# Layer 1 attention: scores and weighted values as whole fp32 products instead of three products of split operands

## The chip, the cores and the metric

The kernel runs on one core of a Trainium2 chip. A core has TensorE (PE in the profile, its weight loads are PEld), VectorE (DVE), ScalarE (ACT), GpSimd (POOL) and SyncE (SP), which issues the DMA transfers. The time is device microseconds of one execution; the profile is of another execution of the same program, taken by the hardware profiler.

## The reference

Eight sequences of 128 rows with 512 channels go through two layers of cross-attention and feed-forward. The change is in the attention of layer 1:

```python
x = _rmsnorm(hidden_states, ln_weight)            # (8, 128, 512)
h_q = (x @ w_q.T).reshape(b, lq, 32, 128)         # queries, 32 heads of 128
h_k = (key_value_states @ w_k.T).reshape(b, lk, 32, 128)
h_v = (key_value_states @ w_v.T).reshape(b, lk, 32, 128)
score = jnp.einsum('bqhd,bkhd->bhqk', h_q, h_k) + position_bias[None]
score = jnp.where(m, score, -jnp.inf)
score = jax.nn.softmax(score, axis=-1)
score = jnp.where(m, score, 0.0)
attn = jnp.einsum('bhqk,bkhd->bqhd', score, h_v).reshape(b, lq, 32 * 128)
return hidden_states + attn @ w_out.T
```

Layer 0 is attention with rotary positions and shared keys and values, and both layers have a feed-forward block after the attention.

## The kernel before

**Numbers.** TensorE multiplies a "reduced" form of fp32 (fp32r) in one go. To keep fp32 accuracy an operand is split into hi (its rounded form) and lo (the rest), and a product is made of three: hi x hi, hi x lo, lo x hi (`PARTS`). A split costs two instructions: ScalarE copies the PSUM bank to hi, VectorE writes bank minus hi to lo (`evacuate` and `lows`, L733 and L1503). Layer 0's scores are the exception: `QT0` and `KT0` are whole fp32 tiles, multiplied as such (L1050).

**Loop.** Layer 1 runs 16 iterations of two heads each: `body(0)`, a loop over 1 to 14, and `body(15)`. `Layer.steps` writes out the order of one head as tokens, and all engines follow the same list, each doing its own part of a token; nothing is reordered at run time. K, Q and V are projections of 512 columns into one of four PSUM banks (`ring`), K and Q 12 matmuls each, V 24 of half the width. S is the scores of four sequences (u is the half), M adds mask and bias and takes the maximum, E the exponentials, N the sum's inverse and (on GpSimd, L1894) the normalising, T turns the probabilities, PV multiplies values by turned probabilities for two sequences, O is the output projection of one sequence (6 matmuls, L1025). I is a weight item: ScalarE makes its hi (L701), GpSimd its lo (L1883). C adds mask and position bias on GpSimd for the other head.

**Layer 1 scores.** For each sequence `scores` makes one matmul of 256 columns (Q hi against K hi and K lo, side by side) and one of 128 (Q lo against K hi), L1059 and L1061. The result lies in two shares, so `mask_and_max` adds twice (L1551, L1556) before the maximum (L1558). The shares of one half need both score banks, so the scores of u = 1 wait until the second add of u = 0 is done (`masked_ready`).

**Layer 1 PV.** `attend` does the same with values and turned probabilities (L1107, L1109). Its result is two shares too: ScalarE copies one out (L739), VectorE adds the other (L1528), ScalarE makes hi (L745), VectorE lo (L1535). The turned probabilities are split by L762 and L1586 before.

**Opening.** Ahead of the loop the last rows of the feed-forward are normalised (L1433 to L1462), the first K, Q and V units are projected, and the KV and QB weights are split, all in program order. The first scores wait until every opening unit's bank is freed. In the last iteration PV of head 0 comes late, followed by T, PV of head 1 and the eight O units, after which VectorE adds each output to the rows and takes their statistics (L1574, L1406) for the tail.

Of the kernel before, what the change touches and what calls it, by code (L numbers as in the profile page):

```python
# [11 lines left out]
B = 8  # L12
# [264 lines left out]
def xattn_ffn_kernel(nc, x, ctx_t, stream, mask0, mask1, cos_sin, ident_in, position_bias, ln_weight, b12, b3,  # L277
                     tail_wvd, tail_auxv, tail_wvu, tail_keys, tail_wr, tail_logrel, tail_cols, tail_scalars, out):
    es = ExitStack()
    with es:  # L280
# [12 lines left out]
        PVO_BOTH = sb("PVO", [128, 2, 5 * T], F32R)  # L293
# [7 lines left out]
        with ExitStack() as layer0_only:  # L301
            QT0 = layer0_only.enter_context(nc.sbuf_tensor("QT0", [128, T], F32))
            KT0 = layer0_only.enter_context(nc.sbuf_tensor("KT0", [128, T], F32))
        QT = [sb(f"QT_{p}", [128, T], F32R) for p in ("hi", "lo")]
        KT_BOTH = sb("KT", [128, 2, T], F32R)
        KT = [KT_BOTH[:, p, :] for p in range(2)]
# [72 lines left out]
        half_masked = sem("half_masked")  # L379
# [9 lines left out]
        share_in = sem("share_in")  # L389
        pv_ready = sem("pv_ready")  # L390
# [57 lines left out]
        def values(layer, part):  # L448
            return VO[part][:, 0:B * layer.v_cols].rearrange("p (b n) -> p b n", b=B)

        def destination(layer, unit):
            kind, j, u = unit
            if kind == "Q":
                return both(QT, lambda t: t[:, u * HALF:(u + 1) * HALF])
            if kind == "K":
                return both(KT, lambda t: t[:, u * HALF:(u + 1) * HALF])
            if kind == "V":
                return both(VO, lambda t: t[:, u * HALF:(u + 1) * HALF])
# [3 lines left out]
            return both(OT, lambda t: t[:, j, u * 2 * S:(u + 1) * 2 * S])  # L462

        def as_destination(layer, unit, bank):

            if layer.shared_kv and unit[0] == "PV":
                return bank[:].rearrange("p (b h q) -> p b h q", b=2, h=2)
            return bank[:]

        def turned_to(layer, j):  # L470

            return PT[j % 2 if layer.shared_kv else 0]
# [7 lines left out]
        def hi_count(layer, i, unit):  # L480

            base = 0 if layer is L0 else HI_L1
            if i is None:
                return base + (layer.first if layer is L0 else layer.opening).index(unit) + 1
            if layer is L0:
                return layer.count(i, ("K", "Q", "PV"), unit, len(layer.first))
            order = [t for t in layer.units[layer.kind(i)] if t[0] != "O"]
            return layer.before(i, base + len(layer.opening), ("K", "Q", "V", "PV")) + order.index(unit) + 1
# [104 lines left out]

        def share_sum(unit):

            return rows[:, unit[2] // 2, unit[2] % 2 * 2 * S:(unit[2] % 2 + 1) * 2 * S].rearrange("p (b q) -> p b q", b=2)

        def shares(i, unit):

            return ring[ring_bank(L1, i, unit)][:].rearrange("p (b e q) -> p b e q", b=2, e=2)  # L600
# [93 lines left out]
        def _(act):  # L694
# [40 lines left out]
            def share_copy(i, unit):  # L735


                act.wait_ge(ring_filled, ring_count(L1, i, unit))
                act.activation(share_sum(unit), shares(i, unit)[:, :, 0, :], ACT.Copy).then_inc(share_in, 1)  # L739

            def share_high(i, unit):

                act.wait_ge(ring_freed, ring_count(L1, i, unit))
                hi = destination(L1, unit)[0].rearrange("p (b q) -> p b q", b=2)
                act.activation(hi, share_sum(unit), ACT.Copy).then_inc(hi_done, 1)  # L745

# [12 lines left out]
            def turned_high(layer, i, j, u):  # L759

                act.wait_ge(t_filled, layer.soft(i, j, u))
                act.activation(turned_to(layer, j)[0][:, u, :], turned[u][:], ACT.Copy).then_inc(pt_hi, 1)  # L762

            def attention(layer):
# [8 lines left out]
                def body(i, last):  # L773
                    for unit in tokens_of(layer, i, last):
# [8 lines left out]
                        elif layer is L1 and unit[0] == "PV":  # L783
                            share_copy(i, unit)
                            if unit[2] % 2 == 1:
                                share_high(i, ("PV", unit[1], unit[2] - 1))
                                share_high(i, unit)
                        elif unit[0] in ("K", "Q", "PV") or layer is L1 and unit[0] == "V":
# [83 lines left out]
            evacuate(L1, None, L1.opening[0])  # L872
            evacuate(L1, None, L1.opening[1])
            early(L1, "QB", Y_RING + B)
            roots(2, 1)
            for unit in L1.opening[2:6]:
                evacuate(L1, None, unit)
            rows_high(2, range(4, B))
            for unit in L1.opening[6:]:
                evacuate(L1, None, unit)  # L880
# [98 lines left out]
        def _(pe):  # L979
# [37 lines left out]
            def output(layer, i, unit):  # L1017
# [5 lines left out]
                for h in range(2):  # L1023
                    for k, (a, e) in enumerate(PARTS):
                        mm = pe.matmul(bank[:], OT[a][:, h, b * S:(b + 1) * S], W["O"][e][:, h * D:(h + 1) * D],  # L1025
# [3 lines left out]
            def scores(layer, i, j, u):  # L1029
# [14 lines left out]
                if layer is L0:  # L1044
                    if not (j == 0 and layer.kind(i) == "first"):

                        pe.wait_ge(masked_ready, layer.soft(i, j, u) - 2)
                    for t in range(4):
                        at = (4 * u + t) * S
                        mm = pe.matmul(score[u][:, t * S:(t + 1) * S], QT0[:, at:at + S], KT0[:, at:at + S], start=True, stop=True)  # L1050
                    mm.then_inc(s_filled, 1)
                    return
                if u == 1:
# [1031 lines left out]
```

## Time and profile before

| | |
|---|---|
| median of 3 runs | 1611.06 us (1609.28 to 1612.76) |
| the profiled execution's own time | 1609.92 us |
| its span | 1608.1 us |
| PE busy in the span | 1567.0 us (97%) |
| DVE, ACT, POOL busy | 66%, 49%, 40% |
| mean granted TensorE clock | 0.995 |

Busy time of an engine is the union of its instructions. In a timeline row the first number is the start in us from the span's start, the second how long the row lasts. PE instructions overlap, so the price of one is the distance of its start to the next start, not its length.

### The profile page before, as it was taken

How to read it: one execution, taken by the hardware profiler on the slowest of the kernel's cores; microseconds unless marked ns; L12 is line 12 of the kernel's file. 1: busy time of each engine (PE TensorE's matmuls, PEld its weight loads, DVE VectorE, ACT ScalarE, POOL GpSimd, SP SyncE). 2: the span in 40 equal slices, each digit the busy share in tenths (PEclk: the TensorE clock that was granted, in tenths of full speed). 3: DMA queues.
4: the chain of work that ended last, by engine and by line, in shares of the span. 5: the costliest groups of instructions: out<-in, count | busy, mean ns of one | idle time of the engine just before them, and what ended most of it. 6: DMA issues, size and time to landing. Idle time of an engine off the chain costs nothing.

```text
span 1608.1 us, 25969 instructions
## 1 busy us (share of the span) xinstructions
PE 1567.0 (97%) x8793; PEld 1344.0 (84%) x8793; DVE 1066.9 (66%) x1848; ACT 783.0 (49%) x2076; POOL 639.2 (40%) x427
## 2 busy tenths in 40 slices
PE   5999999999999998999999999999999999999998
PEld 4788888888888886887888888888888888888884
DVE  7767667676767678886556555655565556555676
ACT  4656554464655454435444544454445444544444
POOL 3544444453544335644242424242424242424222
PEclk9999999999999999999999999999999999999999
DMA  5101011010101002102111111111111111111101
GB/s 197 40 27 53 29 37 39 26 47 19 51 26 40 26 13 73 46 6 76 40 46 38 45 38 46 37 46 38 46 37 46 38 47 36 45 39 48 34 1 53
DMA packets 27002, 68.89 MB, mean 43 GB/s; under 512 B 4211, under 2 KB 9781, under 8 KB 26965
## 3 DMA queue, kind: packets, MB, share of 16 engines
q1 hardware_dynamic: 26676, 68.22, 12.7%
q8 instruction: 21, 0.34, 0.1%
q10 hardware_dynamic: 288, 0.20, 0.0%
q14 instruction: 17, 0.13, 0.0%
HBM read 66.31 MB, written 2.10 MB: 43 GB/s over the span
## 4 chain that ended last, share of the span: by engine, by line
PE 57%; DVE 2%; issue 1%; ACT 1%; DVEq 0%; ACTq 0%
PE ring L998 22%; PE ring L1025 11%; PE ring L1013 10%; PE scores L1059 3%; PE ring L1107 2%; PE turned L1087 2%; PE ring L1280 1%; PE scores L1061 1%; PE ring L1109 1%; PE scores L1263 1%; PE ring L1263 1%; PE turned L1263 1%; PE ring L1304 0%; PE ring L1311 0%; DVE xT_lo L1422 0%
## 5 line engine op out<-in xcount | busy, mean ns | idle before, releaser
L751 ACT ACTIVATE probs<-probs,nmax 128x128 f32<-128x128 f32 x512 | 199.3, 391 | 315.8 <-DVE nmax L1558 274.1
L1025 PE MATMUL ring<-wO_hi,PVO 128*128 128x512 f32 x1024 | 333.9, 399 | 1.2 <-POOL wO_lo L1883 0.9
L1894 POOL TENSOR_TENSOR probs<-probs,rsum 128x512 f32<-128x512 f32 x128 | 133.2, 1041 | 462.0 <-DVE rsum L1568 431.3
L1025 PEld LDWEIGHTS ring<-wO_hi,PVO 128*128 128x128 f32 x1024 | 193.9, 189 | 49.7 <-issue 1.7
L1574 DVE TENSOR_TENSOR xs<-ring,xs 128x512 f32<-128x512 f32 x256 | 172.6, 687 | 90.0 <-PE ring L1025 88.0
L1025 PE MATMUL ring<-wO_lo,PVO 128*128 128x512 f32 x512 | 203.5, 397 | 0.0
L762 ACT ACTIVATE PVO<-turned 128x512 fp32r<-128x512 f32 x128 | 72.2, 590 | 178.0 <-PE turned L1087 178.0
L1013 PE MATMUL ring<-wKV_hi,cT_hi 128*128 128x256 f32 x512 | 146.1, 285 | 0.0
L1883 POOL TENSOR_TENSOR wO_lo<-raw,wO_hi 128x1024 fp32r<-128x1024 f32 x33 | 80.4, 2435 | 163.1 <-ACT wO_hi L701 163.1
L1013 PE MATMUL ring<-wKV_lo,cT_hi 128*128 128x256 f32 x512 | 142.3, 278 | 0.0
L1013 PE MATMUL ring<-wKV_hi,cT_lo 128*128 128x256 f32 x512 | 141.9, 277 | 0.0
L1889 POOL TENSOR_TENSOR rot<-rot,table 128x512 f32<-128x512 f32 x80 | 103.8, 1299 | 92.0 <-ACT rot L731 92.0
L1025 PEld LDWEIGHTS ring<-wO_lo,PVO 128*128 128x128 f32 x512 | 96.9, 189 | 21.5
L1503 DVE TENSOR_TENSOR PVO<-ring,PVO 128x512 fp32r<-128x512 f32 x128 | 84.7, 684 | 42.5 <-ACT PVO L733 40.9
L998 PE MATMUL ring<-xT_hi,wQA_hi 128*128 128x512 f32 x256 | 104.2, 407 | 3.3 <-DVE xT_lo L1422 3.3
L1883 POOL TENSOR_TENSOR wQB_lo<-raw,wQB_hi 128x1024 fp32r<-128x1024 f32 x26 | 63.5, 2442 | 106.4 <-ACT wQB_hi L701 106.4
L998 PE MATMUL ring<-xT_hi,wQB_hi 128*128 128x512 f32 x256 | 104.3, 407 | 0.0
L998 PE MATMUL ring<-xT_hi,wQA_lo 128*128 128x512 f32 x256 | 100.9, 394 | 0.0
L998 PE MATMUL ring<-xT_lo,wQA_hi 128*128 128x512 f32 x256 | 100.3, 392 | 0.0
L998 PE MATMUL ring<-xT_hi,wQB_lo 128*128 128x512 f32 x256 | 100.2, 391 | 0.0
L998 PE MATMUL ring<-xT_lo,wQB_hi 128*128 128x512 f32 x256 | 99.9, 390 | 0.0
L1013 PEld LDWEIGHTS ring<-wKV_lo,cT_hi 128*128 128x128 f32 x512 | 96.6, 189 | 0.0
(262 smaller groups left out, 3985.8 us busy)
## 6 DMA issues: line engine op xcount, KB each, us to landing
raw<-in_stream SPq DMA_DIRECT2D x111, 512.0 KB, 3.3
xs<-in_x SPq DMA_DIRECT2D x2, 1024.0 KB, 9.0
table<-in_position_bias SPq DMA_DIRECT2D x32, 64.0 KB, 1.7
out<-xs SPq DMA_DIRECT2D x8, 256.0 KB, 2.1
rot<-in_ctx_t SPq DMA_DIRECT2D x1, 512.0 KB, 7.6
prod<-in_ctx_t SPq DMA_DIRECT2D x1, 512.0 KB, 8.4
neg<-in_ctx_t SPq DMA_DIRECT2D x1, 512.0 KB, 8.8
raw<-in_ctx_t SPq DMA_DIRECT2D x1, 512.0 KB, 9.3
```

The costliest lines, as they stand in the source:

```text
L751: ins = act.activation(p, p, ACT.Exp, bias=nmax[:, u, t:t + 1], accum_out=ssum[:, u, t:t + 1])
L762: act.activation(turned_to(layer, j)[0][:, u, :], turned[u][:], ACT.Copy).then_inc(pt_hi, 1)
L998: mm = pe.matmul(bank[:], w[a][:, c, :], src[b][:, c, u * HALF:(u + 1) * HALF], start=(c == 0 and k == 0), stop=(c == C - 1 and k == 2))
L1013: mm = pe.matmul(bank[:, r * n:(r + 1) * n], cT[a][:, c, b * S:(b + 1) * S], w[e][:, c, :], start=(c == 0 and k == 0), stop=(c == C - 1 an ...
L1025: mm = pe.matmul(bank[:], OT[a][:, h, b * S:(b + 1) * S], W["O"][e][:, h * D:(h + 1) * D], start=(h == 0 and k == 0), stop=(h == 1 and k = ...
L1059: pe.matmul(score_both[:, t * 2 * S:(t + 1) * 2 * S].rearrange("p (e k) -> p e k", e=2), QT[0][:, at:at + S], KT_BOTH[:, :, at:at + S], st ...
L1263: mm = pe.matmul(x_bank(n)[:], w[a][:, c, :], xT[b][:, c, u * HALF:(u + 1) * HALF], start=(c == 0 and p == 0), stop=(c == C - 1 and p == 2))
L1503: dve.tensor_tensor(lo, bank, hi.bitcast(F32), ALU.subtract).then_inc(ring_freed, 1)
L1574: dve.tensor_tensor(xs[:, b, :], ring[ring_bank(layer, i, unit)][:], xs[:, b, :], ALU.add).then_inc(ring_freed, 1)
L1883: pool.tensor_tensor(dest_lo, raw[slot][:], dest_hi.bitcast(F32), ALU.subtract).then_inc(w_ready, 1)
L1889: pool.tensor_tensor(r, r, table[:, 1:2, :].to_broadcast([128, 4, HD]), ALU.mult).then_inc(rope_sin, 1)
L1894: pool.tensor_tensor(p, p, rsum[:, u, :].rearrange("p (b a) -> p b a", a=1).to_broadcast([128, 4, S]), ALU.mult).then_inc(p_ready, 1)
```

## The change

The split tiles of layer 1 (`QT` hi and lo, `KT` hi and lo, values and turned probabilities in `PVO`) become whole fp32 tiles: `QT`, `KT`, `V1`, `P1`. Layer 0 now uses the same `QT` and `KT`, and its instructions stay as they were. The attention output of layer 1 is still split, into `OT1`. Core of the diff:

```diff
+        V1 = sb("V1", [128, B, L1.v_cols])
+        P1 = sb("P1", [128, T])
+        OT1 = [sb(f"OT1_{p}", [128, 2, T], F32R) for p in ("hi", "lo")]
...
 # scores, both layers
-                if u == 1:
-                    pe.wait_ge(masked_ready, layer.soft(i, j, 0))
-                    pe.matmul(score_both[:, t * 2 * S:(t + 1) * 2 * S].rearrange("p (e k) -> p e k", e=2), QT[0][:, at:at + S],
-                              KT_BOTH[:, :, at:at + S], start=True, stop=False)
-                    mm = pe.matmul(score_both[:, (2 * t + 1) * S:(2 * t + 2) * S], QT[1][:, at:at + S], KT[0][:, at:at + S],
-                                   start=False, stop=True)
+                if not (layer is L0 and j == 0 and layer.kind(i) == "first"):
+                    pe.wait_ge(masked_ready, layer.soft(i, j, u) - 2)
+                    mm = pe.matmul(score[u][:, t * S:(t + 1) * S], QT[:, at:at + S], KT[:, at:at + S], start=True, stop=True)
...
 # attend (layer 1)
-                    pe.matmul(bank[:, t * 2 * S:(t + 1) * 2 * S].rearrange("p (e q) -> p e q", e=2), v[0][:, b, channels],
-                              PVO_BOTH[:, :, b * S:(b + 1) * S], start=True, stop=False)
-                    mm = pe.matmul(bank[:, (t * 2 + 1) * S:(t * 2 + 2) * S], v[1][:, b, channels],
-                                   PVO[0][:, b * S:(b + 1) * S], start=False, stop=True)
+                    mm = pe.matmul(bank[:, t * S:(t + 1) * S], V1[:, b, j * HD:(j + 1) * HD], P1[:, b * S:(b + 1) * S], start=True, stop=True)
...
 # VectorE: K, Q and V units of layer 1
+            def whole_operand(i, unit):
+                dve.wait_ge(ring_filled, ring_count(L1, i, unit))
+                dve.tensor_copy(whole(L1, unit), ring[ring_bank(L1, i, unit)][:]).then_inc(ring_freed, 1)
...
 # ScalarE: turned probabilities of layer 1
+                if layer is L1:
+                    act.activation(P1[:, u * HALF:(u + 1) * HALF], turned[u][:], ACT.Copy).then_inc(pt_ready, 1)
+                    return
...
 # mask_and_max: one add for both layers
-                dve.tensor_tensor(p4, s4[:, :, 0, :], add, ALU.add).then_inc(half_masked, 1)
-                dve.tensor_tensor(p4, s4[:, :, 1, :], p4, ALU.add).then_inc(masked_ready, 1)
+                dve.tensor_tensor(p4, score[u][:].rearrange("p (b k) -> p b k", b=4), add, ALU.add).then_inc(masked_ready, 1)
...
 # outputs (layer 1)
-                    pe.wait_ge(pv_ready, pv_count(i, ("PV", 1, b // 2)))
+                    pe.wait_ge(ring_freed, layer.ring(i, ("PV", 1, b // 2)))
```

Gone are ScalarE's copies of K, Q and V units, VectorE's `turned_low`, and the four share steps of PV, in place of which one `evacuate` (ScalarE, hi) and one `lows` (VectorE, lo) of 256 columns remain.

TensorE, scores of the second half of head 0 in the first iteration, before (the rows ahead and behind are K projections):

```order
L998 MATMUL ring<-cT_hi,wQB_lo 128x512
L1059 MATMUL scores<-KT,QT_hi 128x256 [waits masked_ready,ring_freed]
L1061 MATMUL scores<-KT,QT_lo 128x128
L1059 MATMUL scores<-KT,QT_hi 128x256
L1061 MATMUL scores<-KT,QT_lo 128x128
L1059 MATMUL scores<-KT,QT_hi 128x256
L1061 MATMUL scores<-KT,QT_lo 128x128
L1059 MATMUL scores<-KT,QT_hi 128x256
L1061 MATMUL scores<-KT,QT_lo 128x128
L998 MATMUL ring<-cT_hi,wQB_hi 128x512 [waits ring_freed]
```

and after:

```order
L968 MATMUL ring<-cT_hi,wQB_lo 128x512
L1019 MATMUL scores<-KT,QT 128x128 [waits masked_ready,ring_freed]
L1019 MATMUL scores<-KT,QT 128x128 x3
L968 MATMUL ring<-cT_hi,wQB_hi 128x512 [waits ring_freed]
L968 MATMUL ring<-cT_lo,wQB_hi 128x512
```

Eight matmuls, with 384 columns for each sequence, became four of 128 columns with fp32 operands. The wait on `masked_ready` now names a count two lower, the scores' own bank one head earlier.

ScalarE in the opening of layer 1, before, from the split of the KV weights to that of the last opening unit:

```order
L701 ACTIVATE wKV_hi<-raw 128x1024 [waits raw_in1,ring_filled]
L717 ACTIVATE xT_hi<-turned 128x4x128 [waits y_turned] x2
L717 ACTIVATE xT_hi<-scores 128x4x128 [waits y_turned] x2
L733 ACTIVATE KT<-ring 128x512 [waits ring_filled] x2
L701 ACTIVATE wQB_hi<-raw 128x1024 [waits raw_in0,ring_filled]
L707 ACTIVATE sd<-ve 128x4 [waits ln_var]
L710 ACTIVATE msq<-msq 128x4 [waits ln_ms]
L733 ACTIVATE QT_hi<-ring 128x512 [waits ring_filled]
L733 ACTIVATE PVO<-ring 128x512 [waits ring_filled] x3
L717 ACTIVATE xT_hi<-turned 128x4x128 [waits y_turned] x2
```

and after:

```order
L691 ACTIVATE wKV_hi<-raw 128x1024 [waits raw_in1,ring_filled]
L707 ACTIVATE xT_hi<-turned 128x4x128 [waits y_turned] x2
L707 ACTIVATE xT_hi<-scores 128x4x128 [waits y_turned] x2
L691 ACTIVATE wQB_hi<-raw 128x1024 [waits raw_in0,ring_filled]
L697 ACTIVATE sd<-ve 128x4 [waits ln_var]
L700 ACTIVATE msq<-msq 128x4 [waits ln_ms]
L707 ACTIVATE xT_hi<-turned 128x4x128 [waits y_turned] x2
```

The split of the QB weights no longer stands behind two copies of K units, which wait for TensorE.

VectorE in the last iteration, before, from the last three V units to the first output (L1574):

```order
L1503 TENSOR_TENSOR PVO<-ring,PVO 128x512 [waits hi_done] x3
L1528 TENSOR_TENSOR rows<-ring,rows 128x256 [waits share_in] x2
L1535 TENSOR_TENSOR PVO<-rows,PVO 128x256 [waits hi_done] x2
L1528 TENSOR_TENSOR rows<-ring,rows 128x256 [waits share_in] x2
L1535 TENSOR_TENSOR PVO<-rows,PVO 128x256 [waits hi_done] x2
L1586 TENSOR_TENSOR PVO<-turned,PVO 128x512 [waits pt_hi] x2
L1528 TENSOR_TENSOR rows<-ring,rows 128x256 [waits share_in] x2
L1535 TENSOR_TENSOR PVO<-rows,PVO 128x256 [waits hi_done] x2
L1528 TENSOR_TENSOR rows<-ring,rows 128x256 [waits share_in] x2
L1535 TENSOR_TENSOR PVO<-rows,PVO 128x256 [waits hi_done] x2
L1574 TENSOR_TENSOR xs<-ring,xs 128x512 [waits ring_filled]
```

and after:

```order
L1459 COPY V<-ring 128x512 [waits ring_filled] x3
L1454 TENSOR_TENSOR OT_lo<-ring,OT_hi 128x256 [waits hi_done] x8
L1506 TENSOR_TENSOR xs<-ring,xs 128x512 [waits ring_filled]
```

Two turned tiles' lo parts and eight share adds are gone from this stretch.

## Rows read from the trace of the kernel before

**Rows 1.** The page, part 1: busy time, share of the span and instructions
```profile
PE 1567.0 (97%) x8793; PEld 1344.0 (84%) x8793; DVE 1066.9 (66%) x1848; ACT 783.0 (49%) x2076; POOL 639.2 (40%) x427
```

**Rows 2.** Windows: length, busy us (instructions) by engine, PEclk, DMA share, GB/s
```profile
900.00:1500.00 600.00, 599.72 (x3578) 527.73 (x3577) 358.49 (x674) 275.06 (x767) 208.70 (x133) 1.00 0.12 41
744.50:748.50 4.00, 4.00 (x12) 3.10 (x11) 2.87 (x6) 2.72 (x14) 1.04 (x1) 0.57 0.01 2
1550.50:1557.00 6.50, 6.49 (x23) 5.84 (x24) 3.84 (x10) 4.46 (x10) 0.00 (x0) 0.50 0.00 0
```

**Rows 3.** Who waited for whom, 900 to 1500 us: total, times, longest
```profile
PEld ring L1025 <- issue: 1.7, 10, 0.2
```

**Rows 4.** TensorE timeline, a layer 1 score block: start, length
```profile
1116.28 0.28 PE L1059 MATMUL scores<-KT,QT_hi 128*128 128x256 f32 x1
...
1117.09 0.22 PE L1061 MATMUL scores<-KT,QT_lo 128*128 128x128 f32 x1
1117.15 0.45 PE L998 MATMUL ring<-cT_hi,wQA_hi 128*128 128x512 f32 x1
1117.44 0.39 PE L998 MATMUL ring<-cT_lo,wQA_hi 128*128 128x512 f32 x1
```

**Rows 5.** TensorE timeline, a layer 0 score block of whole products
```profile
302.71 1.06 PE L1050 MATMUL scores<-KT,QT 128*128 128x128 f32 x8
303.52 0.48 PE L998 MATMUL ring<-cT_hi,wKV_hi 128*128 128x512 f32 x1
303.84 0.40 PE L998 MATMUL ring<-cT_lo,wKV_hi 128*128 128x512 f32 x1
```

**Rows 6.** TensorE timeline, from the last PV to the first O
```profile
1131.77 0.22 PE L1109 MATMUL ring<-PVO 128*128 128x128 f32 x1
1132.02 0.49 PE L1025 MATMUL ring<-wO_hi,PVO 128*128 128x512 f32 x1
```

**Rows 7.** GpSimd and VectorE timelines in the opening of layer 1
```profile
701.18 2.43 POOL L1883 TENSOR_TENSOR wQB_lo<-raw,wQB_hi 128x1024 fp32r<-128x1024 f32 x1 [4.13 <-ACT wQB_hi L701]
...
701.79 1.84 DVE L1433 TENSOR_TENSOR msq<-mv,rstd 128x4 f32<-128x4 f32 x1
703.66 0.16 DVE L1435 TENSOR_TENSOR msq<-msq,rstd 128x4 f32<-128x4 f32 x1
```

**Rows 8.** TensorE and VectorE timelines around the first scores of layer 1
```profile
719.47 0.39 PE L998 MATMUL ring<-xT_hi,wQA_lo 128*128 128x512 f32 x1
721.31 0.35 PE L1059 MATMUL scores<-KT,QT_hi 128*128 128x256 f32 x1 [1.46 <-issue]
...
720.52 0.69 DVE L1503 TENSOR_TENSOR QT_lo<-ring,QT_hi 128x512 fp32r<-128x512 f32 x1 [3.11 <-ACT QT_hi L733]
```

**Rows 9.** VectorE, layer 0, by line: count, busy us, mean ns, idle before
```profile
L1617 DVE COPY rows<-ring 128x512 f32<-128x512 f32 x16 | 10.9, 684 | 7.9 <-PE ring L998 7.9
```

**Rows 10.** TensorE timeline, second score block of head 1, first iteration
```profile
740.77 0.39 PE L998 MATMUL ring<-cT_lo,wQA_hi 128*128 128x512 f32 x1
740.99 0.40 PE L998 MATMUL ring<-cT_hi,wQA_lo 128*128 128x512 f32 x1
743.31 0.36 PE L1059 MATMUL scores<-KT,QT_hi 128*128 128x256 f32 x1 [1.92 <-DVE probs L1556]
```

**Rows 11.** The page, part 5: count, busy us, mean ns, idle before
```profile
L751 ACT ACTIVATE probs<-probs,nmax 128x128 f32<-128x128 f32 x512 | 199.3, 391 | 315.8 <-DVE nmax L1558 274.1
L1894 POOL TENSOR_TENSOR probs<-probs,rsum 128x512 f32<-128x512 f32 x128 | 133.2, 1041 | 462.0 <-DVE rsum L1568 431.3
```

**Rows 12.** TensorE timeline, last iteration
```profile
1546.61 0.36 PE L1107 MATMUL ring<-PVO 128*128 128x256 f32 x1 [0.64 <-DVE PVO L1503]
...
1550.51 0.52 PE L1107 MATMUL ring<-PVO 128*128 128x256 f32 x1 [1.91 <-DVE PVO L1586]
...
1553.92 0.73 PE L1025 MATMUL ring<-wO_hi,PVO 128*128 128x512 f32 x1
```

**Rows 13.** VectorE timeline, last iteration, the first output
```profile
1556.83 0.69 DVE L1574 TENSOR_TENSOR xs<-ring,xs 128x512 f32<-128x512 f32 x1 [0.92 <-PE ring L1025]
```

More of the change, by code:

```diff
@@ L299, in xattn_ffn_kernel @@
         GT = [v[:, :].rearrange("p (j t) -> p j t", j=4) for v in VO]
[L301 to L306, printed above, removed]
+        QT = sb("QT", [128, T])
+        KT = sb("KT", [128, T])
         raw = [sb(f"raw{n}", [128, ITEM]) for n in range(3)]
@@ L446, in item_of, with values, whole @@
             return ("QA", "QB")[j]
-        def values(layer, part):
-            return VO[part][:, 0:B * layer.v_cols].rearrange("p (b n) -> p b n", b=B)
-        def destination(layer, unit):
[L452 to L458, printed above, removed]
+        def values(part):
+            return VO[part][:, 0:B * L0.v_cols].rearrange("p (b n) -> p b n", b=B)
+        def whole(layer, unit):
+            kind, _, u = unit
+            if kind == "V":
+                per = B // layer.v_units
+                return V1[:, u * per:(u + 1) * per, :].rearrange("p b n -> p (b n)")
+            return (KT if kind == "K" else QT)[:, u * HALF:(u + 1) * HALF]
+        def destination(layer, unit):
+            _, j, u = unit
             if layer.shared_kv:
                 return both(OT, lambda t: t[:, :, u * 2 * S:(u + 1) * 2 * S].rearrange("p h (b q) -> p b h q", b=2))
-            return both(OT, lambda t: t[:, j, u * 2 * S:(u + 1) * 2 * S])
+            return both(OT1, lambda t: t[:, j, u * 2 * S:(u + 1) * 2 * S])
         def as_destination(layer, unit, bank):
@@ L480, in hi_count @@
         def hi_count(layer, i, unit):
-            base = 0 if layer is L0 else HI_L1
             if i is None:
-                return base + (layer.first if layer is L0 else layer.opening).index(unit) + 1
+                return layer.first.index(unit) + 1
             if layer is L0:
                 return layer.count(i, ("K", "Q", "PV"), unit, len(layer.first))
-            order = [t for t in layer.units[layer.kind(i)] if t[0] != "O"]
-            return layer.before(i, base + len(layer.opening), ("K", "Q", "V", "PV")) + order.index(unit) + 1
+            return HI_L1 + pv_count(i, unit)
         HI_L1 = len(L0.first) + L0.total(("K", "Q", "PV"))
@@ L782, in body @@
                             item(i, last, unit[1])
[L783 to L788, printed above, removed]
+                        elif unit[0] == "PV" or layer is L0 and unit[0] in ("K", "Q"):
                             evacuate(layer, i, unit)
@@ L1090, in attend @@
             def attend(layer, i, j, n):
-                v = [values(layer, p) for p in range(2)]
                 unit = ("PV", j, n)
@@ L1734, in _ @@
             row(2, 5)
-            lows(L1, None, L1.opening[2])
+            whole_operand(None, L1.opening[2])
             row(2, 6)
```

91 lines of the change are left out of this document (20 added, 71 removed).

## The prediction

> **What bounds the kernel now.** I read the page first: TensorE is busy 97% of the span [rows 1]. A share over the whole program hides stages, so the next view was the windows. Over 600 us of the layer 1 loop TensorE is busy 599.72 us at a clock of 1.00, VectorE 358 and ScalarE 275 [rows 2]. The view of waits for the same stretch has no row in which PE waits for another engine; its only row of TensorE is 1.7 us of "issue" ahead of the output projection [rows 3]. So in the loop only what TensorE itself executes counts. Work that the change takes from VectorE and ScalarE there is hidden under TensorE and is worth nothing as such. It can be worth something only where TensorE does stand still, and for that I went through TensorE's timeline for large distances between starts: in the opening of layer 1, in its first iteration, and in its last.
>
> **Term 1, the products in the loop.** Each iteration has 8 blocks of four sequences that change form: two halves of scores and two pairs of PV units for each of two heads. That is 128 blocks in 16 iterations. A block of split products takes 0.87 us from its first start to the start of the projection behind it, and that one is followed after 0.29 us: 1.16 us in all [rows 4]. Layer 0 already runs the new form. Four whole products are eight records and take 0.81 us, and the projection behind is followed after 0.32 us: 1.13 us in all [rows 5]. The difference is 0.03 us a block, and 128 x 0.03 = 3.8 us faster. The rows round to 0.01 us, so the bound is 0.01 to 0.05 us, or 1.3 to 6.4 us. PV as whole products is in no row. Its split form costs what the split scores cost, and its new form has the same shapes as layer 0's whole scores, so I take the same.
>
> A rule speaks against this term. The page FP8 and Floating Point Precision of the Trainium skill (section TensorE Precision Notes) says that true fp32 takes 4 passes through the array, where the split form now makes three products. By it the new form would be longer by one product of 128 columns for each sequence; the sum by that is under the rivals, and the layer 0 block of 0.81 us [rows 5] does not agree with it.
>
> **Term 2, the start of the output projection.** Behind the last PV record the first O matmul starts after 0.25 us [rows 6], where a projection behind a score block starts after 0.06 us [rows 4]. No data is late there: the waits view calls such gaps "issue" [rows 3]. The instructions ahead are eight short ones, and after the change they are four in the program, so TensorE's queue may be less behind; but the waits of that first O matmul stay as many. Bounds: nothing, and 15 x 0.19 = 2.9 us. Nothing decides between the two, so I take half, 1.4 us.
>
> **Term 3, the opening and first iteration.** (a) VectorE's small product msq takes 1.84 us, its twin just behind it 0.16 us [rows 7]. It ends when GpSimd's split of wQB does (701.18 + 2.43 = 703.61 us), so it stood behind GpSimd. That split waited 4.13 us for ScalarE's wQB_hi [rows 7], which in the program stands behind two copies of K units. These copies go, so wQB_hi can follow the rows' hi parts. GpSimd was free from 701.18 - 4.13 = 697.05 us and would be done at about 699.5 us, before VectorE comes to msq. VectorE's normalising of the rows is what the transposes and the second Q half wait for. This gives 1.84 - 0.16 = 1.7 us, of which I take 1.6, as a copy and the lower parts stand between. (b) Before the first scores the last Q matmul starts at 719.47 and the scores at 721.31 us [rows 8]. In between are ScalarE's hi and VectorE's lo of 0.69 us. Now one VectorE copy follows the bank directly; the same copy in layer 0 takes 684 ns [rows 9]. The bank is full at 719.86, so the scores can start near 720.7: 0.6 us. (c) The second scores of head 1 start 2.32 us behind the matmul before them, released by VectorE's second add [rows 10]; a matmul of this kind is otherwise followed after 0.22 to 0.23 us, as the one ahead of it is. VectorE was late because all share steps of four PV units stand ahead of that add. The wait is gone, as each half has its own bank: 2.1 us. What is late next is the turning of head 1. It needs one add and the maximum (VectorE steps of 0.69 us as in [rows 8]), four exponentials of 0.39 us and a normalising of 1.04 us [rows 11], and two small steps of 0.16 us as in [rows 7]: 4.3 us, about 5 with handovers. TensorE has 12 x 0.23 = 2.75 us of projection, a block and another projection to do meanwhile, 6.4 us. It fits, with little room, as VectorE has the PV units' lo parts to do first. (d) After that stall the granted clock is 0.57 over 4 us [rows 2]; it is 1.2 GHz for most of it. TensorE had stood still for 2 us just before. Without the stall: 4 x 0.43 = 1.7 us. Sum of term 3: 6.0 us. Bounds: only (a) and (b), 2.2 us, if the turning is late instead; 6.8 us if the two small gaps that I left out close too.
>
> **Term 4, the last iteration.** Here PV of head 0, the turning, PV of head 1 and O follow each other with nothing between. (a) The third PV unit waits 0.64 us for the lo of the last V unit [rows 12]; a copy without ScalarE ahead ends 0.5 us earlier. (b) PV of head 1 waits 1.91 us for VectorE's lo of the turned probabilities [rows 12], which in the program stands behind ScalarE's hi and all share steps of PV of head 0. Now one ScalarE copy of 512 columns, taken as no longer than VectorE's of 0.69 us, follows the turning, behind one short copy for each PV unit: I estimate a wait of 0.4 us, so 1.5 us. (c) From 1550.5 to 1557 us the clock is 0.50, that is 1.2 GHz, after these waits [rows 2]. At 2.4 GHz the same matmuls take half: 3.2 us. Sum 5.2 us. The first output reaches VectorE at 1556.83 us [rows 13], and from there VectorE's adds and statistics of eight rows set the pace; they move as a whole, so the gain isn't lost behind. If the clock falls all the same, 2.0 us are left.
>
> **At no cost:** the loop's fewer instructions on VectorE and ScalarE (cover: TensorE's 599.72 of 600 us). GpSimd and the DMA queues have the same work, and the order of tokens is the same. If the cover were gone, the price would be the normalising chain at each turning, some 1 us a time.
>
> **The sum:** 3.8 + 1.4 + 6.0 + 5.2 = 16.4 us faster. From the profiled execution's own 1609.92 us it gives 1593.5. That execution is 1.1 us under the median of 1611.06, so I say 1594.
>
> **Rivals.**
> 1. *The gains at both ends come only in part* (22%). The turning of head 1 becomes the new wait in the first iteration and the clock falls in the last one as before. For it: about 1 us of room in term 3 (c), and gaps that stay close together in term 4. Terms 1, 2, 3 (a, b) and 4 (a, b): 3.8 + 1.4 + 2.2 + 2.0 = 9.4 us, so 1602.
> 2. *Slower: a whole product costs by its passes* (6%). One more product of 128 columns costs 0.06 us (1117.09 to 1117.15 us [rows 4]). There are 16 x 32 = 512 sequences' products, so 31 us more in place of term 1: 1611 - 12.6 + 31 = 1629. It decides from 12.6 / 512 = 25 ns a product. Against it stands the layer 0 block [rows 5]. For it, only that values have not been loaded as whole fp32 weights behind turned probabilities in any row.
> 3. *Nothing that can be measured* (4%). The loop's blocks cost 0.1 us more than layer 0's, by what stands around them, and eat the ends' gains: 128 x 0.1 = 13 us against 12.6, so 1611.
> 4. *More than the sum* (8%). Term 2 whole, blocks at 0.05 us and the small gaps closed: 2.9 + 6.4 + 6.8 + 5.2 = 21.3 us, so 1590.
>
> My own forecast has 60%.
>
> **How the numbers follow.** The time is that of the likeliest case, 1594. The range reaches down to 1587, past rival 4, and up to 1603, past rival 1. It leaves out rivals 2 and 3 and some of the error of the terms, under 2 in 10. A change under 0.2% (3.2 us) is about what a measurement of this kernel can't tell from none. Faster: 60 + 22 + 8, less 1 for doubt in them: 89%. Same 4%, slower 7%.
>
> **What would show it.** Term 1: score and PV rows in the loop with eight records, 0.81 us to the next start, and an iteration shorter by 0.2 to 0.5 us between like score blocks. Term 2: the distance of 0.25 us at the first O. Term 3: msq at 0.2 us, no large gap ahead of head 1's second scores, clock 1.00 near 740 us; a gap ahead of the turning instead would be rival 1. Term 4: clock 1.00 and first output some 5 us earlier relative to the last scores. The prediction is wrong if PE's busy time in the loop grows for each iteration, or if TensorE waits for VectorE's copies of K, Q and V there.

## The result and the profile after

The changed kernel takes 1594.24 us (median of 4 runs, 1593.38 to 1595.81) against 1611.78 us of the kernel before on the same chip (4 runs, 1609.28 to 1612.76). The ratio is 0.9895, 95% interval 0.9877 to 0.9912, so 17.5 us faster by the medians. Its profiled execution took 1594.26 us, with a span of 1592.5 us.

The page, part 1. TensorE's busy time fell by 10.2 us against [rows 1], VectorE's by 141, ScalarE's by 146:

```profile
PE 1556.8 (98%) x8793; PEld 1336.8 (84%) x8793; DVE 926.0 (58%) x1592; ACT 637.2 (40%) x1756; POOL 637.6 (40%) x427
```

Windows, the same stretch of the loop as in [rows 2] and those where TensorE stood still or ran slowly (length, busy by engine, then PEclk, DMA share, GB/s). VectorE has 95 us less to do in 600, while TensorE, busy 599.72 us before, could gain little from it there; what it did gain is experiment 6. The clock is 1.00 in each of these windows:

```profile
900.00:1500.00 600.00, 600.00 (x3601) 528.23 (x3600) 263.70 (x500) 175.71 (x546) 215.01 (x138) 1.00 0.13 42
740.00:744.00 4.00, 4.00 (x24) 3.42 (x23) 2.13 (x5) 1.84 (x11) 1.04 (x1) 1.00 0.28 111
744.00:748.50 4.50, 4.50 (x29) 3.90 (x28) 1.63 (x4) 1.89 (x5) 3.52 (x3) 1.00 0.00 0
1537.40:1546.50 9.10, 8.76 (x48) 7.29 (x47) 6.87 (x13) 3.99 (x8) 0.00 (x0) 1.00 0.00 0
```

TensorE's timeline in the loop: a score block (eight records, 0.81 us, and 0.32 us for the first projection matmul, as layer 0's in [rows 5]), and the PV block ahead of the output projection, which now follows at once (O starts 0.80 us behind the block's start; before, 1.06 us, of which [rows 6] shows the end):

```profile
1112.47 1.06 PE L1019 MATMUL scores<-KT,QT 128*128 128x128 f32 x8
1113.28 0.48 PE L968 MATMUL ring<-cT_hi,wQA_hi 128*128 128x512 f32 x1
1113.60 0.40 PE L968 MATMUL ring<-cT_lo,wQA_hi 128*128 128x512 f32 x1
...
1123.42 1.05 PE L1061 MATMUL ring<-P,V 128*128 128x128 f32 x8
1124.22 0.48 PE L995 MATMUL ring<-wO_hi,OT_hi 128*128 128x512 f32 x1
```

The opening, GpSimd and VectorE (to be read beside [rows 7]): GpSimd's split starts 3.24 us behind the first K matmul of layer 1 (695.55 us) where it was 7.42 us behind it (693.76 us), is done before VectorE comes to msq, and msq takes 0.16 us:

```profile
698.79 2.43 POOL L1809 TENSOR_TENSOR wQB_lo<-raw,wQB_hi 128x1024 fp32r<-128x1024 f32 x1
...
703.58 0.16 DVE L1384 TENSOR_TENSOR msq<-mv,rstd 128x4 f32<-128x4 f32 x1
703.77 0.16 DVE L1386 TENSOR_TENSOR msq<-msq,rstd 128x4 f32<-128x4 f32 x1
```

TensorE at the first scores ([rows 8]: 1.84 us between these starts), at the second scores of head 1 ([rows 10]: 2.32 us), and in the last iteration ([rows 12]):

```profile
719.62 0.39 PE L968 MATMUL ring<-xT_hi,wQA_lo 128*128 128x512 f32 x1
720.84 0.35 PE L1019 MATMUL scores<-KT,QT 128*128 128x128 f32 x1 [0.83 <-issue]
...
739.79 0.40 PE L968 MATMUL ring<-cT_hi,wQA_lo 128*128 128x512 f32 x1
740.02 1.06 PE L1019 MATMUL scores<-KT,QT 128*128 128x128 f32 x8
...
1536.65 1.04 PE L1044 MATMUL turned<-ident,probs 128*128 128x128 f32 x8
1538.03 2.02 PE L1061 MATMUL ring<-P,V 128*128 128x128 f32 x16 [0.34 <-ACT P L741]
1539.81 0.48 PE L995 MATMUL ring<-wO_hi,OT_hi 128*128 128x512 f32 x1
```

**Where the time went.** From the first K matmul of layer 1 on, stretches with the same instructions and the same clock repeat from trace to trace to some 0.05 us. Ahead of it they don't: this matmul starts at 693.76 us before, at 695.55 us after, and between 692.9 and 697.0 us in the twelve others, though nothing of layer 0 was changed. So a few us of any single comparison of spans are of no stage that was touched, and the stretches (us between the starts of the matmuls named) say more than the whole:

```
                                            before    after   change
first K of layer 1 -> first scores           27.55    25.30    -2.25
-> first scores of the second iteration      46.91    42.22    -4.69
-> first scores of the last (14 iterations) 750.19   744.89    -5.30
-> last scores                               17.41    17.32    -0.09
-> first output projection                   18.10    14.53    -3.57
-> first matmul of the tail                  14.67    13.12    -1.55
sum                                         874.83   857.38   -17.45
```

The two spans differ by 15.6 us only, since layer 1 starts 1.8 us later in the profile after. That the stretches' 17.45 us equal the 17.5 us of the medians is partly chance: the kernel before ran beside the experiments with medians of 1608.8 to 1610.8 us, 1 to 3 us under its 1611.78 here.

### The profile page after: what moved, and what is told of

Its sections match the earlier page's. It is cut to its first block, busy times and chain, and to the rows that moved or that the text cites. A ratio compares the mean times of both kernels' runs of the same rounds, so it can differ in the third digit from the quotient of the medians.

```text
span 1592.5 us, 25159 instructions
## 1 busy us (share of the span) xinstructions
PE 1556.8 (98%) x8793; PEld 1336.8 (84%) x8793; DVE 926.0 (58%) x1592; ACT 637.2 (40%) x1756; POOL 637.6 (40%) x427
## 4 chain that ended last, share of the span: by engine, by line
PE 58%; DVE 1%; ACT 0%; issue 0%; DVEq 0%; ACTq 0%
PE ring L968 22%; PE ring L995 11%; PE ring L983 11%; PE ring L1061 4%; PE scores L1019 4%; PE turned L1044 2%; PE ring L1231 1%; PE scores L1214 1%; PE ring L1214 1%; PE turned L1214 1%; PE ring L1255 0%; PE ring L1262 0%; DVE xs L1743 0%; DVE rows L1413 0%; PE scores L1105 0%
## 5 line engine op out<-in xcount | busy, mean ns | idle before, releaser
L995 PE MATMUL ring<-wO_hi,PVO 128*128 128x512 f32 x512 | 168.3, 399 | 0.9 <-POOL wO_lo L1809 0.9
L1019 PEld LDWEIGHTS scores<-KT,QT 128*128 128x128 f32 x1024 | 130.7, 192 | 11.1 <-DVE QT L1476 2.6
L1019 PE MATMUL scores<-KT,QT 128*128 128x128 f32 x1024 | 135.6, 275 | 3.1 <-DVE QT L1476 2.1
L995 PEld LDWEIGHTS ring<-wO_hi,PVO 128*128 128x128 f32 x512 | 97.2, 190 | 24.4 <-POOL wO_lo L1809 1.1
L723 ACT ACTIVATE OT_hi<-ring 128x256 fp32r<-128x256 f32 x128 | 47.4, 384 | 166.2 <-PE ring L1061 163.0
L1459 DVE COPY QT<-ring 128x512 f32<-128x512 f32 x64 | 44.3, 692 | 103.8 <-PE ring L968 103.8
L995 PE MATMUL ring<-wO_hi,OT_hi 128*128 128x512 f32 x256 | 102.3, 399 | 0.0
L995 PE MATMUL ring<-wO_lo,PVO 128*128 128x512 f32 x256 | 102.0, 399 | 0.0
L995 PE MATMUL ring<-wO_hi,OT_lo 128*128 128x512 f32 x256 | 100.9, 394 | 0.0
L995 PE MATMUL ring<-wO_lo,OT_hi 128*128 128x512 f32 x256 | 100.9, 394 | 0.0
```

The costliest lines, as they stand in the source:

```text
L723: act.activation(destination(layer, unit)[0], as_destination(layer, unit, bank), ACT.Copy).then_inc(hi_done, 1)
L995: mm = pe.matmul(bank[:], (OT if layer is L0 else OT1)[a][:, h, b * S:(b + 1) * S], W["O"][e][:, h * D:(h + 1) * D], start=(h == 0 and k = ...
L1019: mm = pe.matmul(score[u][:, t * S:(t + 1) * S], QT[:, at:at + S], KT[:, at:at + S], start=True, stop=True)
```

## The experiments

Three groups: the change's halves, term 2's bubble, and the stalls with the clock behind them. Ratios are to the kernel before, on the same chip, with their 95% interval.

**1. Only the scores whole.** K and Q as whole tiles, scores as whole products; V, turned probabilities and PV as before.

```diff
-QT = [sb(f"QT_{p}", [128, T], F32R) for p in ("hi", "lo")]   (KT too)
+QT = sb("QT", [128, T])                                      (KT too)
```

> The kernel before with only the scores of layer 1 as whole products (whole K and Q tiles, one copy by VectorE for a unit); values, turned probabilities and PV stay split. My terms, if they are right and each hangs on the half of the change that I gave it to: half of term 1 (1.9 us), no part of term 2 or 4 (they lie at PV), term 3 (a) and (b) 2.2 us, and 3 (c) and (d) 3.8 us if the whole scores alone take the stall away. Sum 7.9 us, so 1604 us, with the loop's first output projection still starting 0.25 us behind the last PV matmul and the clock still at 0.5 in the last iteration. Rival for 3 (c): VectorE's share steps of PV, which stay here, are what is late; then the stall moves to the turning of head 1, 3 (c) and (d) give nothing, and the time is 1607.

Measured: 1603.72 us, 0.9961 (0.9948 to 0.9974). The opening is 25.29 us, all of its gain. The first iteration is 43.97 us: the stall at the second scores is gone, and a new one stands ahead of the turning, which waits for GpSimd's normalising and through it for VectorE's PV steps. TensorE's timeline there:

```profile
743.93 0.40 PE L993 MATMUL ring<-cT_hi,wQA_lo 128*128 128x512 f32 x1
745.65 0.66 PE L1069 MATMUL turned<-ident,probs 128*128 128x128 f32 x4 [1.32 <-POOL probs L1873]
```

This is the stall that rival 1 named, at 1.49 us above the usual distance. VectorE's add for the first half is as late here as the PV steps make it, and ends 1.15 us behind the start of the second scores (740.51 us):

```profile
740.98 0.68 DVE L1530 TENSOR_TENSOR probs<-scores,rot 128x512 f32<-128x512 f32 x1
```

So in this kernel it is the missing wait that lets the second scores start, and the lateness comes out one step further on, at the turning. The clock stays at 1.00 behind it, so the first iteration is still 2.94 us shorter than before (46.91 us), where the whole change gives 4.69.

**2. Only PV whole.** V and the turned probabilities whole, K, Q and the scores split, with their wait.

> The kernel before with only values and turned probabilities whole and PV as whole products; K, Q and the scores stay split, with their wait for the first half's second add. By my terms: half of term 1 (1.9 us), term 2 whole as the trace after shows it (2.9 us), nothing of 3 (a) and (b), term 4 (5.2 us, of which the trace after shows some 5). For 3 (c) two theories: if the wait of the second scores on the first half's adds makes the stall, it stays, and the time is 1611 less 10.0, 1601. If VectorE's share steps make it, it is gone here too though the wait stands in the program: 3.8 us more, 1597. The halves' gains would then add up to more than the whole change's 17 us.

Measured: 1596.77 us, 0.9924 (0.9912 to 0.9937). First iteration 42.97 us, with no distance over 0.5 us between the first scores and its end: the wait for the first half's adds stands in the program and costs nothing. The add is no longer late: VectorE has four steps for the PV units ahead of it where it had eight, each of 0.41 or 0.42 us. In the first iteration the halves gain 2.94 and 3.94 us, 6.9 together, where the whole gains 4.69: the stall at the second scores goes by either half. (The times, 6.3 and 12.2 us by ratio against 16.9 for the whole, are too coarse to show it.)

**3. The wait back.** The changed kernel, with this edit in `scores`:

```diff
-pe.wait_ge(masked_ready, layer.soft(i, j, u) - 2)
+pe.wait_ge(masked_ready, layer.soft(i, j, u) - (1 if layer is L1 and u == 1 else 2))
```

> The changed kernel with one wait put back: in layer 1 the scores of the second half wait until the first half's add is done, as in the kernel before. In the trace after, VectorE ends that add of head 1 in the first iteration at 738.15 us and TensorE reaches the second scores at 740.02 us. Theory A (VectorE's share steps made the stall of 2.1 us): the wait is met long before and costs nothing, 1594, clock 1.00 near 740 us. Theory B (the wait itself was the cost, as term 3 (c) put it): a gap ahead of the second scores comes back, with the low clock behind it: up to 3.8 us in the first iteration, 1598.

Measured: 1594.83 us, 0.9905 (0.9889 to 0.992), every stretch as after to 0.05 us. Theory A: the late add made the stall, the wait only passed it on. With both halves the add ends at 738.15 us in the trace after, 1.9 us ahead of the second scores.

**4. The O weights' wait moved** (kernel before; the edit shortened):

```diff
-if b == 0:                       # first output projection
-    pe.wait_ge(w_ready, layer.item(i, "O0"))
+if unit == ("K", 0, 1):          # second K unit of the next head
+    pe.wait_ge(w_ready, layer.item(i, "O0"))
```

> The kernel before, all products split, with one edit: TensorE waits for the O weights ahead of the second K unit of the next head and no more at the first output projection. In the loop this takes one separate wait instruction out of three instructions of TensorE's sequencer between the last PV matmul and the first O matmul; the eight short matmuls ahead stay. Theory A (the wait instruction makes the bubble): the distance of 0.25 us falls to about 0.06 us, 15 x 0.19 = 2.9 us less, 1608. Theory B (the eight short matmuls leave the queue behind): nothing changes, 1611.

Measured: 1611.39 us, 1.0008 (0.9998 to 1.0017); the distance goes from 0.25 to 0.23 us. Not theory A.

**5. A third wait** (changed kernel):

```diff
 pe.wait_ge(ring_freed, layer.ring(i, ("PV", 1, b // 2)))
+pe.wait_ge(hi_done, hi_count(layer, i, ("PV", 1, b // 2)))
```

> The changed kernel with one wait more at each second O unit, on ScalarE's count for a PV unit that is long done. In the loop it puts the separate wait instruction back between the last PV matmul and the first O matmul, with only four matmuls ahead. Theory A (the wait instruction makes the bubble): the distance grows from 0.03 us to about 0.2 us again, up to 2.9 us more, 1597. Theory B (short matmuls in the queue): nothing, 1594.

Measured: 1593.15 us, 0.9898 (0.9884 to 0.9912); an iteration takes 53.21 us and the distance is 0.03 us, as after. Not theory A either, and theory B was left over by exclusion alone.

**6. Both waits moved** (kernel before): as in 4, and the wait on the first PV unit's lower part put ahead of the third PV unit.

> The kernel before with both extra waits of the first output projection moved ahead: the one on the O weights to the second K unit, the one on the first PV unit's lower part to the third PV unit (where twelve long matmuls stand ahead). Between the last PV matmul and the first O matmul TensorE's sequencer now has one instruction, as ahead of a projection; the eight short matmuls stay. Theory B in its plain form (eight short matmuls alone make the bubble): 0.23 us again, 1611. Theory C (short matmuls and several waits are both needed; the sequencer has no lead left to hide them behind eight short matmuls, and enough behind four long ones): the distance is 0.06 us, some 0.17 to 0.19 us less for each iteration, 2.7 us, 1608.

Measured: 1623.05 us, 1.0086 (1.0069 to 1.0103). The distance at O is 0.06 us, but TensorE now stands 1.1 us at the third PV unit of each iteration, and the waits view, silent before, names what it waits for:

```profile
PE ring L1107 <- DVE PVO L1539: 10.7, 11, 1.0
```

So all theories that I had written down were wrong: what the first output projection waits for is data, VectorE's lower part of the first PV unit. The rows of the kernel before show it once one knows where to look, VectorE and GpSimd just ahead of the O at 1132.02 us of [rows 6]:

```profile
1130.32 1.57 DVE L1535 TENSOR_TENSOR PVO<-rows,PVO 128x256 fp32r<-128x256 f32 x1
...
1129.18 2.43 POOL L1883 TENSOR_TENSOR wKV_lo<-raw,wKV_hi 128x1024 fp32r<-128x1024 f32 x1
```

VectorE's lower part of the first PV unit takes 1.57 us, its twin just behind it 0.41 us. It overlaps GpSimd's split of the KV weights and ends 0.28 us behind it (1131.61 us). It ends at 1131.89 us and O starts 0.13 us later. This 0.13 us holds in each of the 14 iterations of the loop, in the kernel before and in experiments 1 and 4, where the distances are 0.22 to 0.25, 0.17 and 0.23 us. After the change the lower part is one VectorE instruction with one operand in PSUM, and it ends over a microsecond ahead. The page SBUF — State Buffer of the Trainium skill (section SBUF: two separate sides) has the rule: a VectorE operation with two SBUF inputs and a GpSimd operation that reads SBUF exclude each other for the whole instruction. These rows and msq agree.

The same wait stands behind the stall of the first iteration ([rows 10]). Of the kernel before, VectorE and GpSimd there, and the same two of the changed kernel:

```profile
738.35 1.90 DVE L1535 TENSOR_TENSOR PVO<-rows,PVO 128x256 fp32r<-128x256 f32 x2 [0.15 <-ACT PVO L745]
...
737.22 2.42 POOL L1883 TENSOR_TENSOR wO_lo<-raw,wO_hi 128x1024 fp32r<-128x1024 f32 x1 [0.25 <-ACT wO_hi L701]
```

```profile
735.64 1.76 DVE L1454 TENSOR_TENSOR OT_lo<-ring,OT_hi 128x256 fp32r<-128x256 f32 x4 [0.17 <-ACT OT_hi L723]
...
736.02 2.41 POOL L1809 TENSOR_TENSOR wO_lo<-raw,wO_hi 128x1024 fp32r<-128x1024 f32 x1
```

Before, two lower parts last 1.90 us, where the next two last 0.76 us (from 741.07 us). So some 1.1 of the 2.1 us of that stall are this wait, an estimate from these lengths. After, four lower parts of 0.42 to 0.43 us each, with one operand in PSUM, run beside the same split and none is longer.

**7. The QB weights late** (changed kernel): `early(L1, "QB", ...)` waits for the second K unit.

> The changed kernel, with ScalarE's split of the QB weights in the opening held back until the second K unit is in its bank (about 700.9 us in the trace after), which is where it stood before. Leaves the rest of the opening as it is. Term 3 (a) says: GpSimd's split then runs from about 702 us and VectorE's small product msq, which comes to it at 703.6 us, ends with it at about 705.3 us, so it takes 1.8 us again in place of 0.16, and the first scores come 1.6 us later: 1596. Rival: TensorE has enough queued in the opening, and the rows' second half is not late by as much; then less than 0.5 us comes through, 1594.

Measured: 1594.58 us, 0.9907 (0.9891 to 0.9923), no difference from after that the times can show. The trace shows it: the opening takes 26.42 us, 1.12 more, and msq (VectorE and GpSimd) stands behind the split again:

```profile
701.94 1.34 DVE L1384 TENSOR_TENSOR msq<-mv,rstd 128x4 f32<-128x4 f32 x1
...
700.84 2.42 POOL L1809 TENSOR_TENSOR wQB_lo<-raw,wQB_hi 128x1024 fp32r<-128x1024 f32 x1 [3.63 <-ACT wQB_hi L691]
```

Counted from the first K matmul of layer 1, the split starts 0.49 us earlier than in the kernel before (6.93 against 7.42 us), as its hi part no longer stands behind a K copy. That is what is missing to 1.6.

**8. A stall in the last iteration** (changed kernel): four idle copies of ScalarE ahead of the turned half.

> The changed kernel with four more copies of 512 columns on ScalarE in the last iteration, ahead of the copy of head 1's first turned half: PV of head 1 waits some 2 us longer, in place of the 0.6 us of the trace after. They write a tile that nothing reads. It asks what the low clock costs apart from the stall, term 4 (c). If the stall brings the clock down as in the kernel before, the matmuls of about 6.5 us behind it take twice as long: 2.0 + 3.2 = 5.2 us more, 1599.5. If the clock stays up, 2.0 us more, 1596.

Measured: 1595.67 us, 0.9911 (0.9895 to 0.9927). TensorE's timeline and the window around it: a distance of 2.57 us (0.61 after), and the clock stays up, so the stretch to the first output projection grows by the stall alone, 1.96 us.

```profile
1537.55 0.68 PE L1064 MATMUL ring<-P,V 128*128 128x128 f32 x4 [2.30 <-ACT P L744]
```

```profile
1537.00:1550.00 13.00, 12.45 (x62) 10.43 (x63) 10.37 (x23) 5.23 (x11) 0.16 (x1) 1.00 0.00 0
```

**9. All stalls put back by idle work** (changed kernel): four idle reductions of VectorE ahead of head 1's mask and the scores' wait in the first iteration; in the last, one reduction ahead of the last V copy and three ScalarE copies.

> The changed kernel with TensorE's stalls of the kernel before put back by idle work alone, all products still whole. First iteration: VectorE does four idle reductions ahead of the mask of head 1, and the second scores wait for the first half's add again: a stall of about 2.2 us there. Last iteration: an idle reduction ahead of the copy of the last V unit (some 0.6 us at the third PV unit) and three idle copies of ScalarE ahead of the turned half (2.1 us ahead of PV of head 1). The stalls alone make 1.5 + 2.0 us in the last and 2.2 us in the first iteration. Theory A (the stalls bring the clock down, as terms 3 (d) and 4 (c) take it): clock 0.5 for some 3.5 and 6.3 us behind them and 1.7 + 3.2 us more, 10.5 us in all from the first key matmul of layer 1 to the tail, 1605. Theory B (a stall of this size brings it down in some executions and in some not, as the kernels so far look: it stayed up behind stalls of 1.72, 1.38 and 2.57 us): about 5.7 us, 1600, with the clock at 1.00 at one or both places.

Measured: 1599.62 us, 0.9936 (0.9917 to 0.9954). TensorE's timeline at both places, and windows behind them:

```profile
741.52 0.46 PE L1023 MATMUL scores<-KT,QT 128*128 128x128 f32 x2 [1.93 <-DVE probs L1497]
...
1539.41 1.13 PE L1065 MATMUL ring<-P,V 128*128 128x128 f32 x8 [0.58 <-DVE V L1468]
...
1543.23 0.35 PE L1065 MATMUL ring<-P,V 128*128 128x128 f32 x1 [1.81 <-ACT P L744]
```

```profile
742.50:746.00 3.50, 3.50 (x11) 2.72 (x10) 2.23 (x5) 2.46 (x15) 1.04 (x1) 0.51 0.01 2
1541.00:1556.00 15.00, 13.19 (x67) 10.85 (x66) 11.13 (x25) 7.22 (x15) 0.48 (x1) 1.00 0.00 0
```

In the first iteration the clock falls as before: 45.98 us, 3.76 more than after, of which the stall is 2.1 (2.33 less the usual 0.23) and the clock 1.66. In the last, the stalls are those of the kernel before (0.85 and 2.08 us against 0.86 and 2.18) and the clock stays at 1.00: 2.08 us and no more. That is 5.84 us in all by the stretches, the size of theory B.

**10 and 11. Every score product doubled**, in the changed kernel and in the kernel before (each product issued twice into the same place).

> The changed kernel with each whole score product of layer 1 issued twice into the same place: 256 more whole products of 128 columns. Price of one in place. By the rows of the trace after, a block of four and what is behind take 0.808 + 0.317 us, less 0.23 us for the projection, so 0.224 us each: 57 us more, 1651.

> The kernel before with each pair of split score matmuls of layer 1 (256 and 128 columns) issued twice into the same place: 256 more pairs. By the rows a block takes 0.87 + 0.285 us, less 0.23 us, so 0.231 us for a pair: 59 us more, 1670. The difference to the kernel with doubled whole products, per product, is what term 1 is made of: 7 to 8 ns by these rows, 512 x that is 3.8 us. If it is the instructions and weight loads that make the pair dear, the pair costs more than its 384 columns at the speed of a long matmul (0.17 us).

Measured: 1650.68 us, 1.0254 (1.0235 to 1.0273), and 1663.9 us, 1.034 (1.0321 to 1.036). An iteration has 16 products more. It grows by 3.573 us with whole products (53.207 to 56.780) and by 3.649 with pairs (53.585 to 57.234), and score matmuls alone by 3.574 and 3.683: 0.2234 us a whole product, 0.228 to 0.230 a pair. The second kernel grew by less than 16 x 3.65 = 58.4 us since its clock stayed at 1.00 at both ends and the stall at the second scores of head 1 is 0.9 us shorter; its stalls in the last iteration are 0.86 and 2.18 us, those of the kernel before.

**12. Two small edits** (changed kernel): the first scores no longer wait for the second Q half, and head 1's turning is written between head 0's PV units.

```diff
-    pe.wait_ge(ring_freed, layer.loop_ring)
...
-first + v[:1] + second + v[1:] + pv[0] + t[:1] + t[1:] + pv[1] + o[0]
+first + v[:1] + second + v[1:] + pv[0][:2] + t[:1] + pv[0][2:] + t[1:] + pv[1] + o[0]
```

> The changed kernel with two edits at the two ends of layer 1 where TensorE still stands. The first scores no longer wait for the copy of the second Q half, which they don't read: of 1.22 us ahead of them about 1.0 us should go. In the last iteration the turning of head 1 is written between the PV units of head 0, so that the copy of its first half runs under two PV units: of the 0.61 us ahead of PV of head 1 about 0.5 us should go. Together 1.5 us, 1592.5; at the edge of what can be measured. Rival: the first scores then run into the wait for the second Q half at the second scores, with nothing lost or won at the opening, 1594.

Measured: 1593.99 us, 0.9891 (0.9873 to 0.9909), which can't be told from after. By stretches: opening 24.25 us (-1.05), first iteration 42.58 (+0.36, a new gap of 0.59 us ahead of the first turning), last scores to output 13.86 (-0.67): 1.35 us shorter in all.

## Why the prediction was right, and where it was not

The forecast was 1594 us for 1594.24. That it is met to 0.3 us is luck. By the stretches the change is worth 17.45 us where the sum said 16.4, terms 1 and 2 were wrong in ways that partly cancel, and the two profiled executions differ by 15.7 us only, since layer 1 starts 1.8 us later in the second. The stages and their sizes were mostly right; two of the reasons given were not.

**Term 1** (3.8 us): by the doubled kernels a whole product is 5 to 7 ns cheaper than a pair, 2.4 to 3.5 us for 512. About right, and a little over. My argument against the rule of the Trainium skill (FP8 and Floating Point Precision, TensorE Precision Notes: true fp32 takes 4 passes) was wrong, though. 0.2234 us for 128 columns is what a matmul of 512 columns takes here (0.226 to 0.233 us), so the trace agrees with four passes. I compared passes with products. What the new form really replaced is a pair whose 384 columns would take 0.17 us at the pace of a long matmul and which takes 0.23. The 0.06 us above its columns are what makes up for the fourth pass. Whether they come of the matmuls' shortness or of the second weight load, no run separates. So rival 2 was refuted by the right row, [rows 5], for the wrong reason.

**Term 2** (1.4 us): the step that failed. "No data is late there" is false, and the row of "issue" [rows 3] was taken at its word; the wait is for VectorE behind GpSimd, as experiment 6 showed. Its size follows: in the 14 iterations of the loop the distance is 0.243 us on average, 0.18 over a block that is followed at once, x 15 = 2.7 us, and the change takes it whole. The mechanism was the one of term 3 (a), in another place, and I could have priced it whole.

Terms 1 and 2 together: 0.38 us an iteration, some 6 us, where 5.2 were said.

**Term 3** (6.0 us, range 2.2 to 6.8): the opening gave 2.25 us for (a) and (b), said 2.2; experiment 7 ties 1.1 of it to the QB weights. The first iteration gave 4.69 - 0.38 = 4.3 us for (c) and (d), said 3.8. That VectorE's PV steps made the add late was right. What failed is the reason why the stall goes: "The wait is gone, as each half has its own bank". In the whole change the wait costs nothing put back (experiment 3), and PV's half removes the stall with the wait in place (experiment 2); what counts is that the add is early. Without the wait but with the add still late, the second scores start, and the turning stalls instead (experiment 1). So the room for the turning, which I put at about 1 us, comes from PV's half. And the lateness was not only the number of steps: some 1.1 us of it were VectorE behind GpSimd, as in term 3 (a) and term 2. (d) is 1.66 us by experiment 9, said 1.7. But here too the stall alone does not settle the clock: in experiment 6 it is the same, 2.31 us ahead of the second scores at 744.83 us, and the clock behind it stayed up:

```profile
745.00:751.00 6.00, 6.00 (x32) 4.89 (x32) 3.66 (x9) 4.28 (x19) 1.04 (x2) 1.00 0.00 1
```

**Term 4** (5.2 us): the last three stretches gave 5.2. (b) 2.18 to 0.61 us is 1.56, said 1.5. With experiment 9, whose last iteration has the stalls and not the low clock, both stalls are worth 2.08 us, so (a) is 0.5, as said, and the low clock is the rest, some 3 us, said 3.2. But that the stalls bring it about is shown only in part: with the same stalls the clock fell in the kernel before and in experiments 1, 4 and 6 (for less long in 1 and 6), and stayed up in 9 and 11. In experiment 8, with a stall of 2.57 us, it stayed up too, and in the seven kernels without a large stall there it never fell. What decides among executions with the stall stays open, and so does which share of those 3 us a typical run gains.

The timed runs give an estimate. Of the kernel before, 47 ran beside the experiments; 15 at a mean clock of 0.993 have a mean span of 1609.2 us, 6 at 0.996 of 1606.1, 5 at 0.997 of 1604.9. The changed kernel has three runs at 0.996 (1592.5, 1593.1, 1591.6 us; mean 1592.4) and one at 0.997 (1591.3). At the same clock the change is worth 13.7 us at 0.996 and 13.6 at 0.997; about 3.9 of the 17.5 us are clock, where terms 3 (d) and 4 (c) said 4.9. These means hold the whole program, layer 0 as well.

## What to carry to other kernels

Two instructions that look independent can be one wait: before a gap is called "issue", take VectorE instructions ahead of it that last longer than their like, and look for a GpSimd instruction that ends with them. Work taken from an engine that doesn't bound the loop is worth its price only at the few places where the bound engine stands, here the first and the last iteration and a gap of 0.2 us in each turn of the loop, and two halves of a change can each remove the same stall, so halves don't add up. Where executions differ by microseconds ahead of the changed stage, compare stretches between the same instructions; they resolved 1.1 us that the times could not. And where a wait is taken out, a stall may only have moved: look at the next step that needs the same late result.

## What the runs showed of the hardware

A whole fp32 product of 128 columns leaves two records 0.112 us apart and costs 0.2234 us. Behind a block of them the first long matmul is followed after 0.32 us, where it is 0.29 behind a split block, which takes back part of what the block saves.

In these runs the length of a stall does not tell whether the clock falls: it stayed up behind 2.57 us (experiment 8), behind 0.86 and 2.18 us (experiment 11) and behind 2.31 us in the first iteration (experiment 6), and fell to 0.5 behind 2.31 and 2.33 us at the same place (kernel before and experiment 9). Layer 0's last output projection, just ahead of the feed-forward and left alone by the change, has it at 0.59 over 4.09 us in the kernel before and at 0.50 over 4.70 us in the changed one. From the last transposes ahead of it to the feed-forward's first matmul it is 4.84 us before and 6.04 after, 1.2 of the 1.8 us by which layer 1 starts later in the profile after.

A VectorE subtraction with two operands in SBUF waited for a GpSimd split to end (1.57 us in place of 0.41), and one with an operand in PSUM did not (0.42 to 0.43 us beside such a split), experiment 6.
